# A layer of attention and grouped feed-forward: side jobs, split operations and SyncE's transfers reordered, the maxima's transfers moved to ScalarE

## The chip, the core and the metric

The kernel runs on one core of one Trainium2 chip. The time is device microseconds of one execution. TensorE (PE), VectorE (DVE), ScalarE (ACT) and GpSimd (POOL) compute; SyncE (SP) issues every transfer of the kernel before.

## The reference

The input x has 8 batches of 512 tokens by 128 features. The kernel computes

```
xn  = layernorm(x)
q, k, v = xn @ Wq, xn @ Wk, xn @ Wv            # 16 heads of 8 features
v_r = v @ rope.T                                # rope: 512 positions x 8
att = softmax(q @ k.T / sqrt(8)) @ v_r @ rope   # for each batch and head
ffn = (xn[g] @ W1[g].T + b1[g]) @ W2[g].T + b2[g]   # group g is batch g
out = x + att @ Wo + bo + ffn
```

All of it is in float32. The output has the shape of x.

## The kernel before

**Tiles.** A tile is 128 keys by 512 queries of one head: 8 batches x 16 heads x 4 chunks = 512 tiles. Four heads make a group of 16 tiles; there are 32 groups, four in a batch (group 4b+g is the g-th of batch b). TensorE multiplies each tile twice. `m_tile` (line 275) computes scores with queries on the partitions, from which VectorE takes the row maximum (`reduce_tile`, line 560). `e_tile` (line 286) computes them with keys on the partitions and has the negated maxima among its contraction rows, so that ScalarE can take the exponential straight out of PSUM (`exp_tile`, line 486). `pv` (line 310) multiplies the exponentials by v, four tiles at a time. The m tiles run `LAG` = 26 tiles ahead of the e tiles. Queries and keys are kept as a sum of a high and a low part (`parts`), which GpSimd makes (`split_qk`, lines 678 and 681) and which go through DRAM (`store_q`, `store_k`, `load_stack`) to be laid out as contraction rows in `q_stack` and `k_stack`.

**Visits.** The order is written out by hand, and every engine's program is in visits of three tiles (171 in all; batch b begins with visit ceil(64b/3)). In a visit TensorE does three pairs of an e tile and an m tile; in three visits of four a `pv` follows (visits 1, 5, 9, ... have none); then come, if the tables have them there, the transposition of a group's maxima (`max_transpose`, line 294) and a side job (`side_job`: the projections q, k, v of the next batch, the product W1 W2 as `w12`, the transposed input `xnT`, or half of the output of the batch before, `out0` and `out1`). `MAX_AT` holds the visits of the maxima: 2, 8, 13, 18, 24, 29, 34, 40, ..., thus every sixth or fifth visit. `SIDE_OF` (line 87) holds the side jobs of a batch by their place, the visit counted from the batch's first; it has three rows, which the batches take in turn. ScalarE goes through the same visits: three exponentials, then the copy of `ps_u` where a group ends, the copy of the maxima (`evac_max`), the copy of the side job's result (`evac_side`).

**Rings.** `ps_e` and `ps_m` have three banks each. An e tile, or a transposition of maxima, waits until ScalarE is done with the bank of three slots before it.

**The way of the maxima.** For group G: VectorE reduces 16 tiles; GpSimd splits the result (`split_max`, lines 688 and 691); TensorE transposes it (line 294) and stops there in order if it isn't split yet; ScalarE copies it to `max_rows`; SyncE issues two transfers from there into two rows of each half of `q_stack` (`store_max`, line 819); the first e tile of group G waits for their landing. From the transposition to that e tile there are 5, 6 or 7 other e tiles, by the group.

**The way of the output.** `u` goes to DRAM (`store_u`), comes back as heads and denominators (`load_heads`), VectorE takes reciprocals at place 5 of the next batch, SyncE stores and broadcasts them (`store_rden`, `load_rden`), GpSimd multiplies (`norm`, line 741), and `out0` waits for it on TensorE.

**GpSimd and SyncE** run one list for each batch (lines 757 to 779, and `batch`, lines 852 to 896), in order; a wait in it holds up all that stands behind it. On SyncE, `tiles_done(G)` waits until TensorE has finished group G's e tiles, and `stored(b+1)` until both halves of q and k of the next batch have landed in DRAM; both stand ahead of `load_stack(0)`.

Of the kernel before, what the change touches and what calls it, by code (L numbers as in the profile page):

```python
# [18 lines left out]
GH = 4  # L19
# [56 lines left out]
def max_slot(group):  # L76
# [17 lines left out]
SIDE_AT |= {0: ("xnT", 1), 3: ("k", 1), 5: ("w12", 0)}  # L94
# [11 lines left out]
def build(nc, x, wq, wk, wv, wo, bo, w1, b1, w2t, b2, rope16, headmask, identity, wd, lomask, edge, out):  # L106
    with ExitStack() as ctx:
# [339 lines left out]
        def _(act):  # L447
# [23 lines left out]
            def evac_max(group):  # L471
# [4 lines left out]
                copy(max_rows[:, :], ps_e[0:NP * GH * C, slot % ROUND, 0:P]).then_inc(e_done, 1)  # L476

# [194 lines left out]
        def _(pool):  # L672
# [84 lines left out]
            for b in range(B):  # L757
                split_max(4 * b + 1)
                if b < B - 1:
                    split_qk(b + 1, 0)  # L760
                    split_qk(b + 1, 1)
                split_max(4 * b + 2)
# [3 lines left out]
                if b < B - 1:  # L766
                    pool.wait_ge(side_mm, job("w12", b) + 1)
                    multiply_b1(b + 1)
                if b > 0:
                    norm(b - 1)  # L770
                split_max(4 * b + 3)
                if b + 2 < B:
                    inverse_std(b + 2)
                    normalise(b + 2)
                if b < B - 1:
                    pool.wait_ge(side_evac, job("w12", b + 1) + 1)
                    add_bias(b + 1)
                if b < B - 1:
                    split_max(4 * b + 4)

        @block.sync
        def _(sp):
# [32 lines left out]
            def store_max(group):  # L815
                g = group % NG
                sp.wait_ge(e_done, max_slot(group) + 1)
                for o in range(2):
                    sp.dma_start(q_stack[HALF * o + M_ROWS:HALF * o + E_ROWS, 2 * g:2 * g + 2, :].rearrange(  # L819
                        "k n (c t) -> k (n c) t", c=C).bitcast(F32),  # L820
                                 max_rows[GH * C * o:GH * C * (o + 1), :]).then_inc(max_in[g], 16)

# [29 lines left out]
            def batch(b):  # L852
                last = b == B - 1
                if b > 0:
                    tiles_done(4 * b - 1)
                    load_stack(3)
                    if not last:
                        sp.wait_ge(side_mm, job("w12", b) + 1)
                        load_ffn(b + 1)
                    store_u(b - 1, 3)  # L860
                store_max(4 * b + 1)
                if b > 0:
                    load_heads(b - 1)
                if not last:
# [3 lines left out]
                    store_q(0)  # L868
# [109 lines left out]
```

## Time and profile before

| | us |
|---|---|
| median of 3 runs | 428.01 |
| lowest and highest | 425.16, 428.45 |
| the profiled execution | 426.76 |
| its span, from first to last instruction | 424.9 |

| engine | busy us | share of the span |
|---|---|---|
| TensorE, matmuls | 399.9 | 94% |
| VectorE | 343.9 | 81% |
| ScalarE | 318.9 | 75% |
| GpSimd | 124.3 | 29% |

The table is read from the profile's first part. TensorE's own work fills nearly the whole span, so its idle time, and what ended each piece of it, tells what can be won. The granted clock is full nearly everywhere (mean 0.988), with a few short stretches at half. The times of instructions in the rows further down are microseconds from the start of the span.

### The profile page before, as it was taken

What the parts mean: (1) busy time and instruction counts of PE and PEld (TensorE: products, weight loads), DVE (VectorE), ACT (ScalarE), POOL (GpSimd) and SP (SyncE); (2) the same over time, 40 slices, a digit from 0 to 9 for tenths busy, and PEclk for the clock granted to TensorE, in tenths of its full rate; (3) what the DMA queues carried; (4) which work ended last, traced back from release to release, by engine and by line L of the source; (5) the groups of instructions that cost most, each with busy time, mean ns of one, the idle gap of its engine ahead of it and who ended that gap; (6) DMA issues with size and microseconds to landing.
All of it is one profiled execution on the core that took longest, in us unless ns stands there. A gap on an engine that the chain in (4) does not pass through costs nothing.

```text
span 424.9 us, 7280 instructions
## 1 busy us (share of the span) xinstructions
PE 399.9 (94%) x2534; PEld 185.9 (44%) x2534; DVE 343.9 (81%) x623; ACT 318.9 (75%) x627; POOL 124.3 (29%) x189
## 2 busy tenths in 40 slices
PE   8889989999999899999999999998899989999996
PEld 5454435434453344434443355333454434443433
DVE  2998986979898877999788998898579978899612
ACT  7307876888788766988777887887579877788883
POOL 5172325043411425025420435025140351000100
PEclk9999998999999989999999999999899999999999
DMA  6563551237223461346323461334413451221000
GB/s 167 176 203 117 190 157 53 64 100 254 70 83 109 154 208 25 96 142 216 96 81 109 154 216 51 102 112 172 129 51 109 162 184 58 84 56 59 3 27 25
DMA packets 40712, 49.13 MB, mean 116 GB/s; under 512 B 6650, under 2 KB 23323, under 8 KB 40672
## 3 DMA queue, kind: packets, MB, share of 16 engines
q1 hardware_dynamic: 40676, 48.67, 37.2%
q8 instruction: 20, 0.33, 0.3%
q14 instruction: 16, 0.13, 0.1%
HBM read 27.48 MB, written 20.68 MB: 113 GB/s over the span
## 4 chain that ended last, share of the span: by engine, by line
PE 76%; DMA 9%; ACT 6%; SPq 3%; POOL 2%; DVE 2%; issue 1%; DVEq 0%; POOLq 0%
PE ps_u L310 27%; PE ps_e L286 23%; PE ps_m L275 11%; DMA q_stack<-max_rows 5%; ACT probs L486 4%; PE ps_side L238 3%; PE ps_side L245 2%; PE ps_side L252 2%; PE ps_e L294 2%; PE ps_side L256 1%; SPq L819 1%; DMA k_scratch<-parts 1%; PE ps_side L241 1%; DMA w2T<-in_w2t 1%; DMA k_stack<-k_scratch 1%
## 5 line engine op out<-in xcount | busy, mean ns | idle before, releaser
L560 DVE TENSOR_REDUCE negmax<-ps_m 128x1 f32<-128x512 f32 x512 | 320.1, 683 | 52.2 <-PE ps_m L275 49.4
L486 ACT ACTIVATE probs<-ps_e 128x512 f32<-128x512 f32 x512 | 268.9, 602 | 56.3 <-PE ps_e L286 56.0
L275 PE MATMUL ps_m<-k_stack,q_stack 62*128 62x512 f32 x512 | 184.8, 454 | 2.6 <-DVE k_stack L567 1.3
L286 PE MATMUL ps_e<-q_stack,k_stack 64*128 64x512 f32 x512 | 171.9, 437 | 8.9 <-DMA q_stack<-max_rows 7.9
L310 PE MATMUL ps_u<-probs,v_ones 128*32 128x512 f32 x1024 | 137.2, 608 | 0.2 <-ACT u_sb L449 0.2
L286 PEld LDWEIGHTS ps_e<-q_stack,k_stack 64*128 64x128 f32 x512 | 83.5, 187 | 120.6 <-ACT probs L486 84.3
L275 PEld LDWEIGHTS ps_m<-k_stack,q_stack 62*128 62x128 f32 x512 | 83.1, 186 | 18.1 <-DVE negmax L560 9.1
L688 POOL TENSOR_TENSOR max_parts<-negmax,ones 128x16 fp32r<-128x16 f32 x32 | 7.1, 221 | 165.5 <-DVE negmax L560 165.3
L310 PEld LDWEIGHTS ps_u<-probs,v_ones 128*32 128x32 f32 x1024 | 20.2, 108 | 38.5 <-issue 35.0
L678 POOL TENSOR_TENSOR parts<-qk_f,ones 128x512 fp32r<-128x512 f32 x14 | 14.6, 1040 | 37.6 <-ACT qk_f L449 37.6
L724 POOL TENSOR_SCALAR xn<-x_all,mv,rstd 128x128 f32<-128x128 f32 x28 | 21.9, 794 | 0.7
L449 ACT ACTIVATE max_rows<-ps_e 32x128 f32<-32x128 f32 x32 | 8.5, 264 | 17.6 <-PE ps_e L294 16.6
L449 ACT ACTIVATE u_sb<-ps_u 128x512 f32<-128x512 f32 (+1 forms) x33 | 19.3, 586 | 3.1 <-PE ps_u L310 2.7
L681 POOL TENSOR_TENSOR parts<-qk_f,parts 128x512 fp32r<-128x512 f32 x14 | 17.9, 1280 | 1.1
L294 PE MATMUL ps_e<-ident,max_parts 128*128 128x128 f32 x32 | 10.5, 328 | 6.6 <-POOL max_parts L691 5.9
L294 PEld LDWEIGHTS ps_e<-ident,max_parts 128*128 128x128 f32 x32 | 4.5, 140 | 27.5 <-ACT probs L486 19.4
L741 POOL TENSOR_TENSOR headsn<-heads,rden_all 128x512 f32<-128x512 f32 x7 | 9.0, 1279 | 23.4 <-issue 20.4
L731 POOL TENSOR_TENSOR x_all<-x_all,w12b 128x512 f32<-128x512 f32 x8 | 10.3, 1284 | 17.5 <-ACT w12b L449 17.5
L696 POOL TENSOR_TENSOR b1w<-w2T,b1T 128x512 f32<-128x512 f32 x8 | 8.3, 1040 | 19.4 <-DMA w2T<-in_w2t 9.7
L262 PE MATMUL ps_u<-ones 128*128 128x256 bf16 x79 | 12.4, 315 | 1.0 <-DVE half L624 1.0
L252 PEld LDWEIGHTS ps_side<-w12b,xnT 128*128 128x128 f32 x58 | 8.8, 192 | 8.3 <-issue 8.3
L252 PE MATMUL ps_side<-w12b,xnT 128*128 128x128 f32 x58 | 12.4, 296 | 0.0
(79 smaller groups left out, 218.5 us busy)
## 6 DMA issues: line engine op xcount, KB each, us to landing
q_stack<-q_scratch SPq DMA_DIRECT2D x62, 128.0 KB, 2.5
k_stack<-k_scratch SPq DMA_DIRECT2D x62, 128.0 KB, 2.7
q_scratch<-parts SPq DMA_DIRECT2D x14, 512.0 KB, 3.8
k_scratch<-parts SPq DMA_DIRECT2D x14, 512.0 KB, 3.5
w_sb<-in_w SPq DMA_DIRECT2D x8, 256.0 KB, 3.3
w2T<-in_w2t SPq DMA_DIRECT2D x8, 256.0 KB, 3.6
u_scratch<-u_sb SPq DMA_DIRECT2D x112, 18.0 KB
heads<-u_scratch SPq DMA_DIRECT2D x7, 256.0 KB, 3.4
```

The lines of the kernel that those rows point to most:

```text
L238: return nc.tensor.matmul(bank[:, t0:t1], w, xnT[:, b % 3, t0:t1], start=True, stop=True)
L252: nc.tensor.matmul(cells, xnT[:, b % 3, c * P:(c + 1) * P], w12b[:, b % 3, 0:D], start=True, stop=False)
L275: nc.tensor.matmul(ps_m[:, m % ROUND, :], rows(q_stack, group, i, M_ROWS)[:, c * P:(c + 1) * P], rows(k_stack, group, i, M_ROWS), start=Tr ...
L286: nc.tensor.matmul(ps_e[:, slot % ROUND, :], rows(k_stack, group, i, E_ROWS)[:, c * P:(c + 1) * P], rows(q_stack, group, i, E_ROWS), start ...
L294: nc.tensor.transpose(ps_e[:, slot % ROUND, 0:P], max_parts[:, group % 2, :, :, :, :].rearrange("p o a k n -> p (o a k n)").bitcast(F32), ...
L310: last = nc.tensor.matmul(ps_u[32 * j:32 * j + 32, :], v_ones[:, b % 2, c, GH * g + j, :], probs[:, quarter % 3, j, :], start=(c == 0), st ...
L449: return nc.scalar.activation(dst, src, ACT.Copy)
L486: nc.scalar.activation(probs[:, n // GH % 3, n % GH, :], ps_e[:, E_SLOTS[n] % ROUND, :], ACT.Exp, scale=float(HD) ** -0.5).then_inc(e_done, 1)
L560: nc.vector.tensor_reduce(negmax[:, group % 2, column:column + 1], ps_m[:, m % ROUND, :], AX_X, ALU.max, negate=True).then_inc(m_done, 1)
L678: nc.gpsimd.tensor_tensor(parts[:, o, 0, :], qk_f[:, o, :], ones[:, 0:1].to_broadcast([P, T]), ALU.mult).then_inc(qk_split, 1)
L681: nc.gpsimd.tensor_tensor(parts[:, o, 1, :], qk_f[:, o, :], parts[:, o, 0, :].bitcast(F32), ALU.subtract).then_inc(qk_split, 1)
L724: nc.gpsimd.tensor_scalar(xn[:, c - b * C, :], x_all[:, c * D:(c + 1) * D], mv[:, c:c + 1, 0], rstd[:, c:c + 1], ALU.subtract, ALU.mult).t ...
```

## The change

The tables of side jobs change in two of three rows: for batches 3 and 6 (and 0) k, v, `out0` and `out1` come earlier, at places 3, 5, 9 and 11; for batches 2 and 5 q, k, v, `out0` and `out1` stand at 0, 2, 6, 10 and 12. In batch 0 the table of exceptions keeps the visits of before. `evac_max` on ScalarE now waits for its own copy and issues the two transfers of the maxima itself; SyncE's `store_max` is gone. GpSimd's list has `split_qk` of q ahead of the first `split_max` of the batch, `multiply_b1` ahead of the second, and `inverse_std` and `normalise` ahead of the third. On SyncE `store_k` follows `store_q`, and `load_rden` comes behind `load_stack(0)` and `store_u`.

```
 SIDE_OF = [
-    {1: ("q", 1), 5: ("k", 1), 9: ("v", 1), 13: ("w12", 1), 17: ("xnT", 2), 11: ("out0", -1), 15: ("out1", -1)},
+    {1: ("q", 1), 3: ("k", 1), 5: ("v", 1), 13: ("w12", 1), 17: ("xnT", 2), 9: ("out0", -1), 11: ("out1", -1)},
     {1: ("q", 1), 3: ("k", 1), 7: ("v", 1), 15: ("w12", 1), 19: ("xnT", 2), 11: ("out0", -1), 13: ("out1", -1)},
-    {2: ("q", 1), 6: ("k", 1), 10: ("v", 1), 14: ("w12", 1), 18: ("xnT", 2), 11: ("out0", -1), 13: ("out1", -1)},
+    {0: ("q", 1), 2: ("k", 1), 6: ("v", 1), 14: ("w12", 1), 18: ("xnT", 2), 10: ("out0", -1), 12: ("out1", -1)},
 ]
...
-SIDE_AT |= {0: ("xnT", 1), 3: ("k", 1), 5: ("w12", 0)}
+SIDE_AT |= {0: ("xnT", 1), 5: ("w12", 0), 9: ("v", 1)}
...
                 copy(max_rows[:, :], ps_e[0:NP * GH * C, slot % ROUND, 0:P]).then_inc(e_done, 1)
+                g = group % NG
+                act.wait_ge(e_done, slot + 1)
+                for o in range(2):
+                    nc.scalar.dma_start(q_stack[HALF * o + M_ROWS:HALF * o + E_ROWS, 2 * g:2 * g + 2, :].rearrange(
+                        "k n (c t) -> k (n c) t", c=C).bitcast(F32),
+                                        max_rows[GH * C * o:GH * C * (o + 1), :]).then_inc(max_in[g], 16)
...
             for b in range(B):
+                if b < B - 1:
+                    split_qk(b + 1, 0)
                 split_max(4 * b + 1)
                 if b < B - 1:
-                    split_qk(b + 1, 0)
                     split_qk(b + 1, 1)
-                split_max(4 * b + 2)
                 if b == 0:
                     pool.wait_ge(side_evac, job("w12", 0) + 1)
                     add_bias(0)
-                if b < B - 1:
-                    pool.wait_ge(side_mm, job("w12", b) + 1)
+                if 0 < b < B - 1:
                     multiply_b1(b + 1)
+                split_max(4 * b + 2)
                 if b > 0:
                     norm(b - 1)
-                split_max(4 * b + 3)
+                if b == 0:
+                    pool.wait_ge(side_mm, job("w12", 0) + 1)
+                    multiply_b1(1)
                 if b + 2 < B:
                     inverse_std(b + 2)
                     normalise(b + 2)
+                split_max(4 * b + 3)
                 if b < B - 1:
+                    split_max(4 * b + 4)
                     pool.wait_ge(side_evac, job("w12", b + 1) + 1)
                     add_bias(b + 1)
-                if b < B - 1:
-                    split_max(4 * b + 4)
...
                 if b > 0:
                     tiles_done(4 * b - 1)
                     load_stack(3)
-                    if not last:
-                        sp.wait_ge(side_mm, job("w12", b) + 1)
-                        load_ffn(b + 1)
                     store_u(b - 1, 3)
-                store_max(4 * b + 1)
+                if 0 < b < B - 1:
+                    sp.wait_ge(side_mm, job("w12", b) + 1)
+                    load_ffn(b + 1)
                 if b > 0:
                     load_heads(b - 1)
...
                     store_q(0)
+                    sp.wait_ge(qk_split, 4 * b + 4)
+                    store_k(0)
                 if b > 0:
                     store_rden(b - 1)
-                if not last:
-                    sp.wait_ge(qk_split, 4 * b + 4)
-                    store_k(0)
-                    store_u(b, 0)
-                if b > 0:
-                    load_rden(b - 1)
-                store_max(4 * b + 2)
                 if not last:
                     tiles_done(4 * b)
                     stored(b + 1)
                     load_stack(0)
+                    store_u(b, 0)
+                if b > 0:
+                    load_rden(b - 1)
+                if not last:
                     if b == 0:
                         sp.wait_ge(side_mm, job("w12", 0) + 1)
                         load_ffn(1)
...
```

The first place is GpSimd's list at the start of batch 1 (and alike in each batch up to 6). `parts` is the split of q and then of k, `max_parts` that of a group's maxima, `b1w` the product of `multiply_b1`, `headsn` that of `norm`, and `rstd` and `xn` are written by `inverse_std` and `normalise`. Before:

```order
L688 TENSOR_TENSOR max_parts<-negmax,ones 128x2x8
L691 TENSOR_TENSOR max_parts<-negmax,max_parts 128x2x8
L678 TENSOR_TENSOR parts<-qk_f,ones 128x512
L681 TENSOR_TENSOR parts<-qk_f,parts 128x512
L678 TENSOR_TENSOR parts<-qk_f,ones 128x512
L681 TENSOR_TENSOR parts<-qk_f,parts 128x512
L688 TENSOR_TENSOR max_parts<-negmax,ones 128x2x8
L691 TENSOR_TENSOR max_parts<-negmax,max_parts 128x2x8
L696 TENSOR_TENSOR b1w<-w2T,b1T 128x512
```

With the change, from the same place, the rows of `multiply_b1` left out in the middle:

```order
L684 TENSOR_TENSOR parts<-qk_f,ones 128x512
L687 TENSOR_TENSOR parts<-qk_f,parts 128x512
L694 TENSOR_TENSOR max_parts<-negmax,ones 128x2x8
L697 TENSOR_TENSOR max_parts<-negmax,max_parts 128x2x8
...
L747 TENSOR_TENSOR headsn<-heads,rden_all 128x512
L718 TENSOR_SCALAR rstd<-mv 128x4
L721 TENSOR_TENSOR rstd<-rstd,half 128x4
L730 TENSOR_SCALAR xn<-x_all,mv,rstd 128x128 x4
L694 TENSOR_TENSOR max_parts<-negmax,ones 128x2x8
L697 TENSOR_TENSOR max_parts<-negmax,max_parts 128x2x8
```

The split of q went ahead of the maxima of the batch's second group (4b+1). The last pair of `max_parts` shown is that of its fourth group (4b+3); before, it stood right behind `headsn` and ahead of `rstd`.

The second place is SyncE's list from the stores of q (`q_scratch`) on, in batch 1. Before:

```order
L799 DMA q_scratch<-parts 256x1x512 x2
L841 DMA r_scratch<-rden 128x64
L804 DMA k_scratch<-parts 128x1024 x2
L829 DMA u_scratch<-u_sb 9x512 x4
L845 DMA rden_all<-r_scratch 128x1x512
L819 DMA q_stack<-max_rows 2x8x128 x2
L786 DMA q_stack<-q_scratch 32x2x512 x2
L786 DMA k_stack<-k_scratch 32x2x512 x2
```

With the change:

```order
L807 DMA q_scratch<-parts 256x1x512 x2
L812 DMA k_scratch<-parts 128x1024 x2
L841 DMA r_scratch<-rden 128x64
L794 DMA q_stack<-q_scratch 32x2x512 x2
L794 DMA k_stack<-k_scratch 32x2x512 x2
L829 DMA u_scratch<-u_sb 9x512 x4
L845 DMA rden_all<-r_scratch 128x1x512
```

The broadcast of the reciprocals (`rden_all`) moved behind the stack's loads, and the transfers of the maxima went to ScalarE's list, where they stand thus:

```order
L449 ACTIVATE max_rows<-ps_e 32x128
L480 DMA q_stack<-max_rows 2x8x128 x2
L492 ACTIVATE probs<-ps_e 128x512 x3
L449 ACTIVATE qk_f<-ps_side 128x512
L492 ACTIVATE probs<-ps_e 128x512 x6
```

Here (group 1) they stand between the copy of the maxima and the next visit's exponentials.

## Rows read from the trace of the kernel before

**Rows 1.** TensorE's waits over the span: waiter, releaser, us in total, times, longest us.

```profile
PE ps_e L286 <- DMA q_stack<-max_rows: 7.9, 11, 2.0
PE ps_e L294 <- POOL max_parts L691: 5.9, 3, 2.7
PE ps_side L245 <- DVE y L589: 1.3, 2, 0.7
```

**Rows 2.** SyncE's issues of the maxima, by line: duration ns min/median/max, first and last start.

```profile
L819 SPq DMA_DIRECT2D q_stack<-max_rows x64: 610/621/761, 29.4 to 402.3; - x64
```

**Rows 3.** Timelines of ScalarE, GpSimd, TensorE, SyncE, batch 1: start us, us, instruction.

```profile
88.11 0.60 ACT L449 ACTIVATE qk_f<-ps_side 128x512 f32<-128x512 f32 x1 [0.91 <-PE ps_side L238]
89.90 1.28 POOL L681 TENSOR_TENSOR parts<-qk_f,parts 128x512 fp32r<-128x512 f32 x1
89.84 0.33 PE L294 MATMUL ps_e<-ident,max_parts 128*128 128x128 f32 x1
90.50 1.29 SPq L819 DMA_DIRECT2D q_stack<-max_rows  x2
90.64 1.57 ACT L486 ACTIVATE probs<-ps_e 128x512 f32<-128x512 f32 x3 [0.16 <-PE ps_e L286]
93.11 0.49 PE L286 MATMUL ps_e<-q_stack,k_stack 64*128 64x512 f32 x1 [0.31 <-DMA q_stack<-max_rows]
```

**Rows 4.** Timelines of GpSimd and TensorE where the maxima were split late.

```profile
147.21 0.22 POOL L688 TENSOR_TENSOR max_parts<-negmax,ones 128x16 fp32r<-128x16 f32 x1
147.50 0.22 POOL L691 TENSOR_TENSOR max_parts<-negmax,max_parts 128x16 fp32r<-128x16 f32 x1
147.87 0.30 PE L294 MATMUL ps_e<-ident,max_parts 128*128 128x128 f32 x1 [1.64 <-POOL max_parts L691]
64.30 0.45 PE L294 MATMUL ps_e<-ident,max_parts 128*128 128x128 f32 x1 [2.65 <-POOL max_parts L691]
```

**Rows 5.** Timeline of TensorE, batch 3.

```profile
185.16 0.33 PE L294 MATMUL ps_e<-ident,max_parts 128*128 128x128 f32 x1
187.89 0.39 PE L286 MATMUL ps_e<-q_stack,k_stack 64*128 64x512 f32 x1
198.86 1.16 PE L241 MATMUL ps_side<-wv_sb,xnT 128*128 128x128 f32 x8
```

**Rows 6.** Timelines of SyncE and GpSimd, batch 1.

```profile
97.88 0.91 SPq L804 DMA_DIRECT2D k_scratch<-parts  x2
103.63 0.81 SPq L786 DMA_DIRECT2D q_stack<-q_scratch  x2
105.06 1.28 POOL L741 TENSOR_TENSOR headsn<-heads,rden_all 128x512 f32<-128x512 f32 x1 [3.00 <-DMA rden_all<-r_scratch]
107.97 1.35 SPq L829 DMA_DIRECT2D u_scratch<-u_sb  x4
```

**Rows 7.** Transfers by line: KB each, median us from issue to landing.

```profile
k_scratch<-parts SPq DMA_DIRECT2D x14, 512.0 KB, 3.5
w2T<-in_w2t SPq DMA_DIRECT2D x8, 256.0 KB, 3.6
rden_all<-r_scratch SPq DMA_DIRECT2D x7, 256.0 KB, 3.3
```

**Rows 8.** Timelines of GpSimd and TensorE at group 7's maxima, batch 1.

```profile
110.37 0.19 POOL L712 TENSOR_SCALAR rstd<-mv 128x4 f32<-128x4 f32 x1
111.78 3.13 POOL L724 TENSOR_SCALAR xn<-x_all,mv,rstd 128x128 f32<-128x128 f32 x4
111.25 0.33 PE L294 MATMUL ps_e<-ident,max_parts 128*128 128x128 f32 x1
```

**Rows 9.** The granted clock, from the page (40 slices), and stretches: PE, PEld, DVE, ACT, POOL busy, PEclk.

```profile
PEclk9999998999999989999999999999899999999999
64.04:67.45 3.41, 3.15 (x15) 2.86 (x17) 0.00 (x0) 0.65 (x2) 3.13 (x6) 0.50 0.03 10
149.37:152.78 3.41, 3.41 (x18) 1.03 (x14) 2.55 (x5) 2.24 (x5) 1.06 (x3) 0.50 0.70 236
```

More of the change, by code:

```diff
@@ L813, in tiles_done @@
                 sp.wait_ge(e_ready, E_SLOTS[GROUP * (group + 1) - 1] + 1)
[L815 to L821, printed above, removed]
             def store_u(b, g):
@@ L887, in batch @@
                     store_u(b, 1)
-                store_max(4 * b + 3)
+                if b > 0:
+                    store_y(b - 1)
                 if not last:
@@ L892, in batch @@
                     store_u(b, 2)
-                if b > 0:
-                    store_y(b - 1)
-                if not last:
-                    store_max(4 * b + 4)
             x_rows = x.rearrange("b (c p) d -> p (b c) d", p=P)
@@ L932, in _ @@
             sp.dma_start(x_sb[:, 2 * C:4 * C, :], x_rows[:, 2 * C:4 * C, :]).then_inc(x_more[0], 16)
-            store_max(0)
             sp.dma_start(x_sb[:, 4 * C:B * C, :], x_rows[:, 4 * C:B * C, :]).then_inc(x_more[1], 16)
```

## The prediction

> **What bounds the kernel now.** The summary of busy time comes first: TensorE works for 94% of the span, so only its idle time and its clock can be won, and whatever delays it is lost. Next, TensorE's waits, some 22 us in all. Three kinds are touched by the change [rows 1]: 7.9 us for the landing of maxima, 5.9 us for GpSimd's split of maxima, 1.3 us for the bank of `out1`. The clock is the third view [rows 9]: it dips in three of 40 slices. Each dip is a stretch of 3.41 us at half of full speed (1.2 GHz) that begins during or shortly after one of TensorE's long waits. With TensorE busy for 3.15 to 3.41 us of it, a stretch costs 1.6 to 1.7 us at most; I take 1.5. The timelines come last, because what counts is who is ready when TensorE comes to a group's transposition. I call the start of that transposition T and count from it, since nearly all other work is tied to TensorE's visits and moves with them.
>
> **What it removes.**
> - SyncE's lateness. Of the 7.9 us, five waits of 0.3 to 0.6 us (2.5 us together) occur though SyncE issued at once, as in [rows 3]: transposition at 89.84, issue at 90.50, e tile at 93.11, hence T + 3.27 at the earliest. These stay. The other 5.4 us come after SyncE was busy with q, k or u and go.
> - k and v of batches 3 and 6, q, k and v of batches 2 and 5 come earlier. So the split of k no longer stands ahead of group 10's and group 22's maxima, which cost 1.64 us each [rows 4]: 3.3 us.
> - `out1` no longer sits just ahead of `w12`: 1.3 us [rows 1].
>
> Together 10.0 us.
>
> **What it adds: the split of q ahead of maxima.** In [rows 3] the copy of q ends at 88.71 and its split, made right after, at 91.18: 2.47 us. The maxima of group 5 had been split by then, and T is 89.84. Now their split follows: 0.51 us from its start at 147.21 to its end at 147.72 [rows 4], and TensorE starts 0.15 us after that (147.87). So T becomes 88.71 + 2.47 + 0.51 + 0.15 = 91.84, 2.0 us late. Nothing covers this, since TensorE goes in order. The q job stands at place 1 and T at place 2 in batches 0, 1, 3, 4 and 6, and the timeline gives 1.9 to 2.0 for each: 9.8 us. In batches 2 and 5 q is at place 0, one short visit more ahead; the copy, 2.47, 0.51 and 0.15 together still end some 0.6 us late: 1.2 us. Together 11.0 us.
>
> **The transfers on ScalarE.** An issue takes SyncE 0.62 us [rows 2], two 1.29 to 1.31 us. No row shows one on ScalarE. The bounds are 0 and, if nothing catches up, 32 x 1.31 = 42 us; I take SyncE's duration, the nearest row, with ScalarE standing still for it. It then issues from T + 0.66 to T + 1.97, and three exponentials of 1.57 us [rows 3] end at T + 3.55. They began at T + 0.80 before. The third e tile of the visit after next needs the last bank: without another wait it goes at T + 2.73 (185.16 to 187.89 in [rows 5]), now at about T + 3.6. Six groups (4, 10, 16, 22, 28, 30) have a visit with `pv` and no side job there: 0.8 us each. In fourteen groups the e tile waited until T + 3.27 anyway, or a side job hides most of it, with its copy on ScalarE added: 0.3 us each. In the other twelve a side job on TensorE hides all. 4.8 + 4.2 = 9.0 us. If that cover went, each group would pay 0.8.
>
> A rule speaks for this move. The Trainium skill, "Perfetto Trace Analysis", section "DMA Optimizations", says that spreading issues over the engines that can issue may help where descriptor generation is the bottleneck; SyncE was late for six groups, so it applies here in part. By it alone this term would be 0 and the sum 445.
>
> **The output's chain on SyncE.** `load_rden` now stands behind `load_stack(0)`, thus behind the landing of k in DRAM. Counted from T of group 4b+1 in batches 1 and 4 (k at place 3): TensorE ends the k job at 2.2, ScalarE's exponentials at 3.55, its copy of k at 4.15, the split at 6.6; the second store is issued at 7.1 (0.91 for two [rows 6]) and lands at 10.6 (3.5 [rows 7]); four loads, 0.81 for two [rows 6], to 12.35; `store_u`, 1.35 [rows 6], to 13.75; `rden_all` lands at 17.1 (3.3 [rows 7]); `norm`, 1.28 [rows 6], ends at 18.5.
> - Then GpSimd does `inverse_std` and `normalise`, from 110.37 to 114.91 in [rows 8], 4.54 us, ahead of group 4b+3's maxima: with 0.51 and 0.15 they are ready at 23.7. TensorE would be there at 111.25 - 89.84 = 21.4, and 0.4 later with the terms above. Wait 1.9, twice: 3.8 us.
> - In batches 3 and 6 k comes after one visit with `pv`, but ScalarE sets its copy, so the same clock holds: `norm` is seen at 18.5 after T of group 4b+1. `out0` now stands where v stood, at 198.86 - 185.16 = 13.7 [rows 5], plus the v job that moved ahead of it, 1.0: 14.7. Wait 3.8, twice: 7.6 us. Before, `out0` was two visits and more later and `rden_all` left before the stack's loads.
> - Batches 2 and 5 store k visits earlier, and batch 7 loads no stack: nothing.
>
> In batch 0 `multiply_b1` still waits for its load before group 3's maxima, which cost 2.65 us [rows 4]. The load is issued some 4 us sooner, 4.54 us of `normalise` step ahead of the maxima: 0.6 us more.
>
> **The clock.** Now there are ten waits of 1.9 us or more: five for q, two of 1.9, two of 3.8, and batch 0's. Before, the waits of 2.65 and 1.98 us and one of three near 1.6 us had a half-speed stretch. I take the three longest and half of the other seven, 6.5 stretches against 3: 3.5 x 1.5 = 5.2 us.
>
> **Sum.** 11.0 + 9.0 + 3.8 + 7.6 + 0.6 + 5.2 - 10.0 = 27.2 us on the profiled execution's 426.76: **454 us**. That execution is 1.3 us below the median of 428.01.
>
> **Rivals.**
> - The output's chain isn't late: k lands sooner, or the copy of k isn't held back. For it: 18.5 against 14.7 rests on two landings. Against: 3.8 us is more than both could give. Without 3.8 + 7.6 and some 2.5 stretches (3.7): 439. Chance 0.17.
> - The issue on ScalarE costs nothing: 454 - 9 = 445. For it: no row shows it. Against: SyncE's issues stand one behind the other at 0.62. Chance 0.13.
> - Not slower: q's copy comes early enough that its split is over by T, in place of the maxima's idle wait, and the chain behind it, which begins at the next copy, is in time too. It decides at a copy that ends 3.1 us before T (2.47 + 0.51 + 0.15); [rows 3] have 1.13. Then only ScalarE's 9.0 and 0.6 stand against 10.0 and two stretches (3.0): 426.8 - 3.4 = 423. Chance 0.12, split around 1% below.
> - ScalarE doesn't catch up, because it works for 75% of the span and its queue grows at each group: midway between 9 and 42 for that term gives 454 + 16 = 470. Against: a group lasts some 11.7 us (span over 32 groups, start and end taken off) and its work with the issues 10.7. Chance 0.08. The Trainium skill, "Perfetto Trace Analysis", section "DMA Instruction — HWDGE (DVE, Sync)", counts into an issue's duration the wait for a generator that two sequencers share; by that, issues that meet SyncE's would be longer than 0.62.
>
> **Numbers.** The forecast has 0.50, its own range 445 to 463: the q term is firm within 1 us, ScalarE's may be 5 to 14, the chain's 8 to 14, the clock's 2 to 9. The range of 8 in 10 takes in the rivals at 439 and 445 and leaves out 423 and 470: **436 to 466**. About 1% is what a measurement of this kernel can tell from no change: faster by more than that 0.05, within it 0.08, slower 0.87.
>
> **What would show it.** In the profile after: TensorE's wait for `max_parts` in five to nine places, 1.9 us each, with the split of q just ahead on GpSimd; a wait of `out0` for `headsn` of 3 to 4 us in batches 3 and 6; issues of 0.6 us on ScalarE with nothing beside them; e tiles waiting for exponentials 0.3 to 0.8 us after most groups; no late issue of maxima; six or seven half-speed stretches. Wrong would be the forecast if T of group 5 weren't late, or if ScalarE's issues were much shorter.

## The result: 466 us, slower by 9%

| | before | after |
|---|---|---|
| median, us | 427.32 | 466.25 |
| lowest and highest, us | 425.16, 428.45 | 463.93, 469.23 |
| profiled execution and its span, us | 426.76, 424.9 | 469.23, 467.4 |
| mean granted clock of the profiled execution | 0.988 | 0.951 |

The ratio is 1.092, with an interval of 1.084 to 1.100. That is 38.9 us at the medians, where 27.2 were forecast. The profiled execution after is the slowest of four, so its trace shows 42.5 us more span than that of before. Two of the experiments below (`x2_chain_undone`, `y2_tables_alone`) were profiled in a disturbed execution; of those two only single waits are read, and their medians without that execution are 452.62 and 423.95 us.

First the summary of busy time of the changed kernel, then two of its 40-slice strips.

```profile
PE 419.0 (90%) x2534; PEld 188.0 (40%) x2534; DVE 344.3 (74%) x623; ACT 316.4 (68%) x627; POOL 123.9 (26%) x189
PE   8898978989898999986999897989999859998996
PEclk9879997989999999989799898999999999998999
```

TensorE did the same 2534 matmuls. Its idle time (span less busy) rose from 25.0 to 48.4 us, and its busy time from 399.9 to 419.0. The second part is matmuls at half clock, and matmuls that run in single file where they ran in pairs, as the experiments show. TensorE's waits, to be read against [rows 1], are waiter, releaser, us in total, times, longest us.

```profile
PE ps_e L294 <- POOL max_parts L697: 18.6, 10, 3.5
PE ps_side L252 <- POOL headsn L747: 10.8, 4, 4.9
PE ps_e L286 <- ACT probs L492: 9.1, 20, 1.4
PE ps_e L286 <- DMA q_stack<-max_rows: 1.5, 2, 0.8
```

Before, the third of these kinds was small:

```profile
PE ps_e L286 <- ACT probs L486: 1.0, 5, 0.2
```

The landing of maxima is nearly gone from the list (7.9 to 1.5), as are the split of k ahead of groups 10 and 22 (3.3) and the wait of `out1` (1.3). Waits for exponentials rose by 8.1 us; the experiments come back to them. Three other things stand out. The first is the split of q. These are the timelines of ScalarE, GpSimd and TensorE at group 5 (start us, us, instruction), the place of [rows 3]:

```profile
97.29 0.60 ACT L449 ACTIVATE qk_f<-ps_side 128x512 f32<-128x512 f32 x1 [0.92 <-PE ps_side L238]
99.08 1.26 POOL L687 TENSOR_TENSOR parts<-qk_f,parts 128x512 fp32r<-128x512 f32 x1
100.60 0.22 POOL L697 TENSOR_TENSOR max_parts<-negmax,max_parts 128x16 fp32r<-128x16 f32 x1
100.97 0.45 PE L294 MATMUL ps_e<-ident,max_parts 128*128 128x128 f32 x1 [1.87 <-POOL max_parts L697]
```

The copy of q ends at 97.89, its split at 100.34, the maxima's at 100.82, and TensorE has stood still for 1.87 us. Five groups wait 1.82 to 1.88 us, two (batches 2 and 5) 0.87: 11.05 us.

The second is the output's chain. In batch 3, T of group 13 is 201.71; here are ScalarE, SyncE, GpSimd and TensorE from there to `out0` of batch 2's rows:

```profile
202.34 1.28 ACTq L480 DMA_DIRECT2D q_stack<-max_rows  x2
203.66 1.58 ACT L492 ACTIVATE probs<-ps_e 128x512 f32<-128x512 f32 x3 [1.35 <-PE ps_e L286]
206.44 0.60 ACT L449 ACTIVATE qk_f<-ps_side 128x512 f32<-128x512 f32 x1 [1.20 <-PE ps_side L238]
209.54 0.83 SPq L812 DMA_DIRECT2D k_scratch<-parts  x2
214.49 0.80 SPq L794 DMA_DIRECT2D q_stack<-q_scratch  x2
217.75 0.56 SPq L845 DMA_DIRECT2D rden_all<-r_scratch  x1
221.48 1.26 POOL L747 TENSOR_TENSOR headsn<-heads,rden_all 128x512 f32<-128x512 f32 x1 [7.21 <-issue]
222.89 0.76 PE L252 MATMUL ps_side<-w12b,xnT 128*128 128x128 f32 x2 [4.90 <-POOL headsn L747]
```

The order is the forecast one: k's store, the stack's loads behind its landing, `rden_all` last, `norm`, then TensorE. But `norm` ends at T + 21.0, not 18.5, and the wait is 4.90, not 3.8. A first part of the lateness shows in the third row: ScalarE's copy of k ends at T + 5.3 instead of 4.15, and it waited 1.20 us for TensorE, not for its own exponentials. TensorE ran the k job at half clock, as the next table says. A second part is the landing of k: the second of its two stores is issued at 209.93 and lands at 214.41, 4.5 us later, where 3.5 were taken. TensorE comes to `out0` at T + 16.3, not 14.7, so that only 1.1 us of the lateness is seen as a longer wait.

The third is the clock. Windows of the granted clock, three of the nine half-speed stretches: stretch, its length, busy us and instructions of PE, PEld, DVE, ACT and POOL, then PEclk, DMA share and GB/s.

```profile
70.24:77.07 6.83, 5.51 (x25) 3.36 (x25) 1.89 (x3) 2.22 (x5) 1.10 (x3) 0.50 0.02 5
203.36:206.78 3.42, 3.42 (x12) 1.00 (x6) 1.03 (x2) 1.92 (x4) 0.00 (x0) 0.50 0.61 222
220.43:227.26 6.83, 4.37 (x18) 2.81 (x22) 1.53 (x3) 1.57 (x3) 5.50 (x7) 0.50 0.03 5
```

The first begins inside group 3's wait of 3.47 us, the second 1.65 us after group 13's wait, the third inside that of `out0`. The nine together last 44.4 us at 1.2 GHz, 13 times the shortest of 3.41, against three times before (10.2 us, [rows 9]); 10.2 of the 44.4 are a stretch at 19 to 29 us, which came and went from kernel to kernel for no reason that the edits give.

On ScalarE, an issue takes what it took SyncE [rows 2] (duration ns min/median/max, first and last start):

```profile
L480 ACTq DMA_DIRECT2D q_stack<-max_rows x64: 620/621/1255, 33.1 to 444.6; - x64
```

### The profile page after: what moved, and what is told of

It is laid out like the page before. It is cut to its first block, busy times and chain, and to the rows that moved or that the text cites. A ratio compares the mean times of both kernels' runs of the same rounds, so it can differ in the third digit from the quotient of the medians.

```text
span 467.4 us, 7274 instructions
## 1 busy us (share of the span) xinstructions
PE 419.0 (90%) x2534; PEld 188.0 (40%) x2534; DVE 344.3 (74%) x623; ACT 316.4 (68%) x627; POOL 123.9 (26%) x189
## 4 chain that ended last, share of the span: by engine, by line
PE 55%; POOL 12%; ACT 9%; issue 9%; DMA 7%; ACTq 4%; SPq 2%; DVE 2%; POOLq 0%; DVEq 0%
PE ps_e L286 18%; PE ps_u L310 17%; PE ps_m L275 7%; ACT probs L492 5%; DMA k_scratch<-parts 4%; ACTq L480 4%; POOL parts L687 3%; POOL parts L684 3%; PE ps_side L238 2%; PE ps_side L252 2%; POOL xn L730 2%; PE ps_side L245 2%; ACT qk_f L449 2%; PE ps_e L294 2%; PE ps_side L256 1%
## 5 line engine op out<-in xcount | busy, mean ns | idle before, releaser
L275 PE MATMUL ps_m<-k_stack,q_stack 62*128 62x512 f32 x512 | 193.7, 467 | 1.7 <-DVE k_stack L573 1.3
L286 PE MATMUL ps_e<-q_stack,k_stack 64*128 64x512 f32 x512 | 183.2, 451 | 10.9 <-ACT probs L492 9.1
L286 PEld LDWEIGHTS ps_e<-q_stack,k_stack 64*128 64x128 f32 x512 | 86.1, 190 | 136.4 <-ACT probs L492 103.0
L310 PE MATMUL ps_u<-probs,v_ones 128*32 128x512 f32 x1024 | 139.2, 616 | 0.2 <-ACT u_sb L449 0.2
L275 PEld LDWEIGHTS ps_m<-k_stack,q_stack 62*128 62x128 f32 x512 | 86.1, 192 | 13.8 <-DVE negmax L566 7.3
L294 PE MATMUL ps_e<-ident,max_parts 128*128 128x128 f32 x32 | 10.5, 329 | 19.1 <-POOL max_parts L697 18.6
L252 PE MATMUL ps_side<-w12b,xnT 128*128 128x128 f32 x58 | 14.2, 331 | 10.8 <-POOL headsn L747 10.8
L252 PEld LDWEIGHTS ps_side<-w12b,xnT 128*128 128x128 f32 x58 | 10.1, 217 | 19.3 <-issue 19.3
L262 PE MATMUL ps_u<-ones 128*128 128x256 bf16 x79 | 13.9, 342 | 1.0 <-DVE half L630 1.0
L702 POOL TENSOR_TENSOR b1w<-w2T,b1T 128x512 f32<-128x512 f32 x8 | 8.3, 1040 | 19.8 <-ACT b1T L449 11.7
L449 ACT ACTIVATE qk_f<-ps_side 128x512 f32<-128x512 f32 x14 | 8.4, 602 | 7.3 <-PE ps_side L238 7.0
```

Of the source, the lines that this page charges most:

```text
L252: nc.tensor.matmul(cells, xnT[:, b % 3, c * P:(c + 1) * P], w12b[:, b % 3, 0:D], start=True, stop=False)
L275: nc.tensor.matmul(ps_m[:, m % ROUND, :], rows(q_stack, group, i, M_ROWS)[:, c * P:(c + 1) * P], rows(k_stack, group, i, M_ROWS), start=Tr ...
L286: nc.tensor.matmul(ps_e[:, slot % ROUND, :], rows(k_stack, group, i, E_ROWS)[:, c * P:(c + 1) * P], rows(q_stack, group, i, E_ROWS), start ...
L294: nc.tensor.transpose(ps_e[:, slot % ROUND, 0:P], max_parts[:, group % 2, :, :, :, :].rearrange("p o a k n -> p (o a k n)").bitcast(F32), ...
L310: last = nc.tensor.matmul(ps_u[32 * j:32 * j + 32, :], v_ones[:, b % 2, c, GH * g + j, :], probs[:, quarter % 3, j, :], start=(c == 0), st ...
L449: return nc.scalar.activation(dst, src, ACT.Copy)
```

## The experiments

The expectations weigh mainly two theories. By one, each of the four parts costs what the prediction gave it, and the rest of the miss is the clock behind the long waits. By the other, the issues on ScalarE cost more than 9 us.

### The split of q after the maxima

```
             for b in range(B):
-                if b < B - 1:
-                    split_qk(b + 1, 0)
                 split_max(4 * b + 1)
                 if b < B - 1:
+                    split_qk(b + 1, 0)
                     split_qk(b + 1, 1)
```

> The changed kernel with one thing undone: GpSimd splits the maxima of group 4b+1 ahead of q again. Theory A (waits, and the clock that falls after them): the seven waits for maxima that are split late (1.8 to 1.9 us five times, 0.9 twice, 11.0 in all) go, and with them about three of the half-speed stretches at 1.5 us: 466 - 15 = 451 us, from 447 to 455. Theory B (the clock has nothing to do with the waits): 466 - 11 = 455 with as many half-speed stretches as before this edit. Theory C (the waits hide others behind them, the output's chain above all, which then becomes longer by as much): 460 or more, and out0 waits 6 us in place of 4.9.

Measured: 457.53 us (454.82 to 459.96), 1.071 of the kernel before (1.062 to 1.080). So 9 us came back, where 15 were expected. TensorE's waits:

```profile
PE ps_side L252 <- POOL headsn L747: 11.7, 4, 4.8
PE ps_e L286 <- ACT probs L492: 10.5, 22, 1.4
PE ps_e L294 <- POOL max_parts L697: 6.9, 2, 4.9
```

The seven waits for q's split (11.05) are gone, but 3.7 us of them came back as other waits: 1.4 at group 3, 1.4 for exponentials, 0.9 at `out0`. Group 3 now waits 4.9 us, where it was 3.5: TensorE comes to it 3.0 us sooner (65.1 against 68.1), and `multiply_b1`, which stands ahead of its maxima and waits for the load of `w2T`, begins only 1.6 us sooner (61.8 against 63.4). The clock stayed at 0.954 to 0.962. In the profiled execution the half-speed stretches last 34.1 us in place of 44.4, and 20.5 of these lie at the waits of group 3 and of `out0` in batches 3 and 6, which this edit leaves.

### The output's chain as before

```
                 if not last:
+                    store_u(b, 0)
+                if b > 0:
+                    load_rden(b - 1)
+                if not last:
                     tiles_done(4 * b)
                     stored(b + 1)
                     load_stack(0)
-                    store_u(b, 0)
-                if b > 0:
-                    load_rden(b - 1)
-                if not last:
```

> The changed kernel with one thing undone: SyncE issues store_u of the batch's first group and the broadcast of the reciprocals ahead of load_stack(0) again. Theory A: the broadcast leaves some 4.4 us sooner, so out0's waits of 4.9 us in batches 3 and 6 fall to about 0.5, those of 0.7 and 0.2 go, and the maxima of groups 7 and 19 (2.0 us late) are in time: 14.9 us of waits, and some four half-speed stretches (6 us): 466 - 20 = 446 us, from 441 to 451. Theory B (the clock doesn't depend on waits): 451. Theory C (the chain is late for another reason, such as GpSimd's own order or late reciprocals): out0 still waits over 3 us, 460 or more.

Measured: 452.93 us (450.59 to 461.05), 1.059 (1.049 to 1.068): 13 us less than the change, where 20 were expected. Its waits:

```profile
PE ps_e L294 <- POOL max_parts L697: 13.9, 8, 2.8
PE ps_side L252 <- POOL headsn L747: 3.9, 2, 1.9
```

`out0` waits 3.9 us in place of 10.8, and the waits of groups 7 and 19 are gone; the waits for the split of q stay. The mean granted clock, between 0.945 and 0.967 in the change's executions, is 0.973 to 0.977 here.

### Both orders undone

The two edits above in one kernel. What is left of the change are the tables, ScalarE's issues and some smaller moves that no run isolates: `multiply_b1`, `inverse_std` and `normalise` ahead of maxima and `split_max(4b+4)` ahead of `add_bias` on GpSimd, `load_ffn` and `store_y` in other places on SyncE.

> The changed kernel with both orders undone: maxima of group 4b+1 split ahead of q, and store_u and the broadcast of the reciprocals ahead of load_stack(0); ScalarE's issues, the tables and the rest of the change stay. Each alone gave -9 and -14 us. Theory A (the waits are separate places of one chain on TensorE, so they add): 466 - 9 - 14 = 443 us, from 438 to 447, and most half-speed stretches are gone, with what is left being ScalarE's 17, batch 0's longer wait and the clock. Rival (one of them only hid the other, so that together they give no more than the larger): 450 or more.

Measured: 435.1 us (433.9 to 438.57), 1.020 (1.014 to 1.026). The two orders together cost 31 us, more than 9 + 13; 23 were expected. TensorE's waits:

```profile
PE ps_e L286 <- ACT probs L492: 11.9, 23, 1.4
PE ps_side L252 <- POOL headsn L747: 3.4, 2, 1.7
PE ps_e L294 <- POOL max_parts L697: 0.9, 1, 0.9
```

The waits for GpSimd fell from 29.4 (18.6 + 10.8) to 4.3, while those for exponentials rose by 2.8: 22 us. The clock is 0.984 to 0.992, with one half-speed stretch in the profiled execution, 6.8 us near the start. The other 9 us of the 31 came with this higher clock. The profiled executions show where the two edits help each other. TensorE's idle time falls by 7.8 us with the first alone and by 21.0 with both, its busy time by 6.6 and 13.4. The wait at group 3 is 3.5 us in the change, 4.9 with the first edit, 2.8 with the second and 0.9 with both.

With the chain undone SyncE also issues `load_ffn(1)` sooner: `multiply_b1` begins at 59.1 us with both edits, at 61.8 with the first alone and at 63.4 in the change. Each single edit left long waits with their stretches; both together left no wait over 1.8 us.

What remains over the kernel before is 8 us (435.1 against 427.04). `y1_scalar_issues_alone` (+11.7) and `y2_tables_alone` (-3.8), below, add up to 7.9, so the smaller moves cost nothing that shows.

### The long waits filled with spare matmuls

TensorE does extra transposes into a free bank right before eight of the transpositions that wait, and 40 before `out0` of batches 3 and 6; nothing uses their output.

```
+                if group in FILL:
+                    begin(sum(at < MAX_AT_OF[group] for at in SIDE_AT))
+                    keep_warm(ps_side[:, :], FILL[group])
                 pe.wait_ge(max_split, 2 * group + 2)
...
                     if name == "out0":
+                        if b in (2, 5):
+                            keep_warm(bank, 40)
                         pe.wait_ge(norm_done, b + 1)
```

> The changed kernel with all its orders and waits kept, and TensorE kept at work in its ten longest waits: ahead of eight late transpositions 14 to 28 spare matmuls into the side jobs' bank, ahead of out0 in batches 3 and 6 forty of them. They compute nothing that is used. The waits stay as long, but TensorE is busy in them. Theory A: the half-speed stretches that follow these waits go (9 of some 13 x 3.41 us in the profiled execution), and the time falls by 8 to 14 us to 452 to 458, with a mean granted clock of 0.985 or more. Theory B (the clock falls for another reason): 466 and the same clock of 0.95 to 0.97. If the spare work only pushes real work back: over 468.

Measured: 461.39 us (458.17 to 463.01), 1.082 (1.072 to 1.092). The clock rose to 0.980 to 0.993 as intended, and the time fell by 5 us only (from 466.25, and from 467.12 when the change ran again), with intervals that overlap. In the two profiled executions the difference is 11.0 us, for 37.6 us less at half speed (44.4 against 6.8): 1.0 us for each 3.41, not 1.5. The spare matmuls cost little themselves: no interval from one T to the next grew by more than 0.4 us. So the clock cost some 5 us at the medians and 11 in the profiled execution; the expectation had 8 to 14. The clock alone doesn't explain the miss.

### ScalarE's issues alone

The kernel before, with the statements of the change that let ScalarE issue the transfers, and without `store_max`.

> The kernel before with one thing of the change: ScalarE issues the transfers of the maxima, SyncE's issues of them are gone; all orders of before stay. Theory A (an issue holds ScalarE for 0.62 us and the third exponential of the next visit is 0.3 to 0.8 us late): +9.0 for ScalarE, -5.4 for SyncE's lateness (and -1 for the e tiles that waited until T + 3.27 and are now counted with ScalarE's 9), with three or four half-speed stretches: 427 + 3 = 430 us, from 427 to 434. Theory B (the missing 12 us of the forecast are ScalarE's issues): 438 or more. Theory C (the issue costs nothing): 422.

Measured: 440.67 us (439.14 to 443.0), 1.032 (1.024 to 1.040): 11.7 us more than before at the medians (14 by the ratio), where the prediction's prices give about 3. TensorE's waits, against [rows 1]:

```profile
PE ps_e L286 <- ACT probs L492: 12.2, 24, 1.4
PE ps_e L286 <- DMA q_stack<-max_rows: 4.0, 4, 1.5
PE ps_e L294 <- POOL max_parts L697: 3.3, 2, 1.6
```

The net of 11.7 hides a gain: 3.9 us less for the landing of maxima and 2.6 less for GpSimd, since SyncE now issues the loads of batch 0's `w2T` sooner. The move itself thus costs 11.7 + 3.9 + 2.6 = 18 us; the mean clock, 0.980 to 0.988, is about that of the kernel before beside it (0.976 to 0.991). The issues are where the miss is. The waits for landings that are left are those of groups 2, 14, 26 and 29. Their first e tile goes at T + 4.45 to 5.11, though the issue starts at T + 0.66, where before, after as prompt an issue, it went at T + 3.26 to 3.29 (groups 5, 8, 17, 20 and 29, the five prompt ones that waited). Group 29 has that prompt issue in both kernels; SyncE, ScalarE and TensorE there, before (T at 380.73) and with ScalarE issuing (T at 392.22):

```profile
381.39 1.28 SPq L819 DMA_DIRECT2D q_stack<-max_rows  x2
383.47 0.60 SPq L837 DMA_DIRECT2D heads<-u_scratch  x1
384.00 0.49 PE L286 MATMUL ps_e<-q_stack,k_stack 64*128 64x512 f32 x1 [0.60 <-DMA q_stack<-max_rows]
```

```profile
392.29 0.60 SPq L836 DMA_DIRECT2D heads<-u_scratch  x1
392.88 1.28 ACTq L480 DMA_DIRECT2D q_stack<-max_rows  x2
396.67 0.79 PE L286 MATMUL ps_e<-q_stack,k_stack 64*128 64x512 f32 x1 [0.83 <-DMA q_stack<-max_rows]
```

SyncE's 256 KB load went behind the maxima in its list and now goes ahead of them, and the e tile goes 1.2 us later. In the other three groups, too, SyncE issues loads between 1.7 us ahead of T and 1.5 behind it. That these loads hold the maxima up is the likely reason; no run moved them alone.

### One transfer on each engine

The kernel before; `evac_max` issues the first half of the maxima, and SyncE's `store_max` the second.

```
+                g = group % NG
+                act.wait_ge(e_done, slot + 1)
+                for o in (0,):
+                    nc.scalar.dma_start(...)
...
-                for o in range(2):
+                for o in (1,):
                     sp.dma_start(...)
```

> The kernel before, with one of the two transfers of the maxima issued by ScalarE and the other by SyncE. Both issued by ScalarE cost 12 us net. Theory A (the loss is the time that ScalarE stands still, beyond the slack that its three banks give, 1.31 us then and 0.65 now): each group's loss falls from about 0.8 to about 0.2 us, 429 + 2 = 431 us, from 428 to 434. Theory B (any transfer on ScalarE's queue costs, for instance since it lands later beside SyncE's bulk): 437 or more.

Measured: 431.29 us over 10 executions (428.05 to 435.66), 1.007 (1.003 to 1.012). The waits for exponentials are 1.9 us in 7 places, against 12.2 in 24 with both. Net of what SyncE gains, one transfer for each group on ScalarE costs 3 us and two cost 11.7: the second adds some three times what the first does, as it would if the first used up most of the slack. These are ScalarE and SyncE where they issue at the same moment:

```profile
77.57 0.27 ACT L449 ACTIVATE max_rows<-ps_e 32x128 f32<-32x128 f32 x1
77.86 0.62 ACTq L480 DMA_DIRECT2D q_stack<-max_rows  x1
77.86 0.65 SPq L825 DMA_DIRECT2D q_stack<-max_rows  x1
```

In 26 groups the two start together. There ScalarE's takes 0.62 us at the median and SyncE's 0.64, and all but one of the 52 stay under 0.77 (the first of ScalarE's took 1.50); one behind the other, the second would take some 1.24. The prediction weighed a rule of the Trainium skill ("Perfetto Trace Analysis", "DMA Instruction — HWDGE (DVE, Sync)") on a generator that two sequencers share; between ScalarE and SyncE these rows show no such wait, and the measurement decides.

### The tables alone

The kernel before, with the new tables of side jobs and nothing else.

> The kernel before with one thing of the change: the tables of side jobs, all lists of GpSimd and SyncE and the issues of the maxima as before. Theory A: the waits for GpSimd at groups 10 and 22 (1.64 each) go, those of w12 for out1's bank (0.67 each) and the late issues at groups 10, 14 and 22 (3.4 together) too, and two half-speed stretches (3); out0 in batches 3 and 6 waits about 1 us for its norm: 429 - 9 = 420 us, from 417 to 424. Rival (out0 at place 9 is too early whatever the lists are): it waits 4 us or more twice, 428 or more.

Measured: 424.35 us (421.4 to 460.79), 0.985 (0.976 to 0.993): 4 us less than before at the medians, where 9 were expected. In the one profiled execution, whose mean clock was 0.749, `out0` of batches 3 and 6 waits for `norm` twice:

```profile
PE ps_side L252 <- POOL headsn L741: 2.8, 2, 1.5
PE ps_e L286 <- DMA q_stack<-max_rows: 1.6, 3, 0.6
```

The tables are a small gain. The waits that they were to remove, 3.3 us for the split of k and 1.3 for the bank of `out1`, are not among this execution's; `out0` at place 9 gives part of it back.

### The tables, `out0` late enough, and one early load

The kernel before with the new tables, but `out0` and `out1` of batches 3 and 6 at 11 and 15 as before; in batch 0 `load_ffn(1)` goes ahead of the maxima of group 2.

```
+    {1: ("q", 1), 3: ("k", 1), 5: ("v", 1), 13: ("w12", 1), 17: ("xnT", 2), 11: ("out0", -1), 15: ("out1", -1)},
...
                     store_u(b, 0)
+                    if b == 0:
+                        sp.wait_ge(side_mm, job("w12", 0) + 1)
+                        load_ffn(1)
                 if b > 0:
                     load_rden(b - 1)
                 store_max(4 * b + 2)
```

> A version meant to beat both: the kernel before with k and v earlier in batches 3 and 6 (out0 and out1 stay at 11 and 15), q, k, v, out0 and out1 earlier in batches 2 and 5 as in the change, and in batch 0 the load of W1 and W2 issued ahead of the second group's maxima, so that multiply_b1 is done before the third group's are there. Theory A: the tables give 9 us as above and no wait of out0, the early load takes away the wait of 2.65 us at group 3 and the half-speed stretch behind it (1.3): 429 - 14 = 415 us, from 411 to 420. Rival (the clock takes the gain back, since TensorE is then limited by its own stretches at half speed at other places): 423 or more.

Measured: 417.17 us (414.91 to 418.47), 0.970 (0.963 to 0.977). It is faster than both kernels, with TensorE busy for 97% of the span. Which part of the gain over the tables alone is the early load's was not measured. Its largest wait is the landing of maxima that [rows 3] show, 3.8 us in 7 places.

### That kernel, with ScalarE issuing

> The version with tables and early load (417 us), and ScalarE issuing both transfers of the maxima in place of SyncE. There SyncE's lateness costs next to nothing, since TensorE waits 3.8 us for landings in all and five of these seven waits come with a prompt issue. Theory A (ScalarE's issues cost some 17 us by themselves, 0.8 us and more in most groups, whatever else is in the kernel): 417 + 17 - 2 = 432 us, from 428 to 436. Rival (in the kernel before they cost that much only beside its other waits): 426 or less.

Measured: 442.55 us (441.2 to 444.99), 1.035 (1.030 to 1.041), 25 us more than without ScalarE's issues, and 10 more than expected. The two kernels differ in nothing else, so the interval from one group's T to the next can be compared one by one, for 31 intervals. Five of them (those that follow groups 0, 2, 14, 26 and 29) hold a half-speed stretch and add 14.2 us together. The other 26 add 13.7 us, 0.53 each, hence some 16 us for all. The five hold 11.6 us beyond that: waits of 1.5 to 1.6 us stand ahead of three of the stretches (two for the landing of maxima, one whose end the profile doesn't explain), waits of 1.4 for exponentials ahead of the other two. The forecast had 9 / 32 = 0.28. By the group whose maxima are sent:

| group | forecast | measured, us |
|---|---|---|
| 4, 10, 16, 22, 28, 30 (`pv`, no side job) | 0.8 | 0.86, 0.65, 0.85, 0.35, 0.87, 0.80 |
| 12, 24 | 0 or 0.3 | 1.23, 1.26 |
| 9, 21 | 0 or 0.3 | 0.98, 0.96 |
| 3, 5, 6, 8, 11, 15, 17, 18, 20, 23, 27 | 0 or 0.3 | 0.29 to 0.62 |
| 1, 7, 13, 19, 25 | 0 or 0.3 | 0.01 and less |

The second line in rows, group 12: TensorE and ScalarE first with SyncE issuing, then with ScalarE issuing.

```profile
169.10 0.33 PE L294 MATMUL ps_e<-ident,max_parts 128*128 128x128 f32 x1 [0.21 <-ACT probs L486]
171.84 0.50 PE L286 MATMUL ps_e<-q_stack,k_stack 64*128 64x512 f32 x1
172.19 0.63 PE L286 MATMUL ps_e<-q_stack,k_stack 64*128 64x512 f32 x2
170.05 0.58 ACT L449 ACTIVATE xnT<-ps_side 128x512 f32<-128x512 f32 x1
170.53 1.54 ACT L486 ACTIVATE probs<-ps_e 128x512 f32<-128x512 f32 x3
```

```profile
179.78 0.33 PE L294 MATMUL ps_e<-ident,max_parts 128*128 128x128 f32 x1 [0.21 <-ACT probs L492]
183.33 0.50 PE L286 MATMUL ps_e<-q_stack,k_stack 64*128 64x512 f32 x1 [0.73 <-ACT probs L492]
183.82 0.49 PE L286 MATMUL ps_e<-q_stack,k_stack 64*128 64x512 f32 x1
184.31 0.50 PE L286 MATMUL ps_e<-q_stack,k_stack 64*128 64x512 f32 x1
180.87 1.28 ACTq L480 DMA_DIRECT2D q_stack<-max_rows  x2
182.19 0.60 ACT L449 ACTIVATE xnT<-ps_side 128x512 f32<-128x512 f32 x1 [1.35 <-issue]
182.68 3.04 ACT L492 ACTIVATE probs<-ps_e 128x512 f32<-128x512 f32 x6
```

The issues hold up the copy of the side job and then the exponentials. The first e tile of the visit after next goes at T + 3.55 instead of T + 2.74, 0.73 of it idle. Then the three tiles take their banks one at a time as each exponential ends (0.49 us apart) where they took 0.35 and less. This second half stands in the profile as busy time of TensorE, not as a wait. Over the 26 intervals the 13.7 us are 6.5 of idle and 7.3 of busy time, with no half-speed stretch among them. A table of waits alone shows 12.8 us for exponentials in 23 places for this kernel (1.2 in 6 without ScalarE's issues), and so less than the issues cost.

### The change again

> The changed kernel itself, so that it stands beside the others on one chip and its clock is seen in more runs. Theory A (its excess over the forecast of 454 is 8 us of ScalarE's issues and 5 of the clock, both lasting): 464 to 468 us with a mean granted clock of 0.95 to 0.97. Rival (the first measurement was of an unusual chip): below 460.

Measured: 467.12 us (461.97 to 475.72), 1.083 (1.071 to 1.094), with clocks of 0.945 to 0.967. The time repeats within 1 us at the median.

## Why the prediction was wrong

The direction and the main mechanisms were right; the size was 12 us short, and 466.25 lies just outside the range. Term by term, in us (removed terms negative):

| term | forecast | measured | from |
|---|---|---|---|
| split of q ahead of maxima | 11.0 | 11.05 | waits of seven groups |
| ScalarE's issues | 9.0 | 16 to 18 | `y6_best_scalar_issues`, `y1_scalar_issues_alone` |
| groups 7 and 19 behind `norm` | 3.8 | 4.1 | waits 2.02 and 2.08 |
| `out0` of batches 3 and 6 | 7.6 | 10.8 | 4.90, 4.92, and two shorter |
| batch 0 | 0.6 | 0.8 | wait 3.47 against [rows 4] |
| clock | 5.2 | 5 to 11 | `x3_filled_waits`, medians and profiled executions |
| removed | -10.0 | -11.0 | 6.4 + 3.3 + 1.3 |
| sum | 27.2 | 37 to 45 | 38.9 between the medians, 42.5 between the profiled executions |

- **The step that failed is the term "transfers on ScalarE".** Its price for one issue, 0.62 us with ScalarE standing still, was right, and so was its choice against the bound 0. Its sorting of the groups was not. The six groups without a side job paid about the 0.8 given to them (0.65 to 0.87, and one 0.35). The other 26 were given 0 or 0.3, on average 0.16, because a side job on TensorE would hide the lateness, its copy adding little. The 20 of them that can be read paid 0.47 on average, and up to 1.26: a copy on ScalarE queues behind the issues as the exponentials do, and lateness that survives one visit reaches the next. The own range of "5 to 14" for this term was too narrow, while its upper bound, 42, was never approached; the rival at 470, "ScalarE doesn't catch up", sized that term 16 higher and is also not what happened: each group starts with the lateness of the last one mostly paid, and the cost per interval doesn't grow over the kernel.
- **The chain was late by more than forecast.** The sequence was right, but T + 4.15 for the end of k's copy took a k job at full clock. It ran at half speed after the wait for q's split, and the copy ended at T + 5.3: 1.1 of the 2.5 us by which `norm` was late. Another 1.0 is the landing of k, 4.5 us from its issue and not 3.5. The waits and the clock were summed as independent terms; here one feeds the other. The three undo experiments show that the two orders don't add up either: 9 + 13 apart, 31 together.
- **The q term held in each part**: a copy, a split and a maxima's split one behind the other, 1.82 to 1.88 us in five groups and 0.87 in two.
- **The clock term came out right at the median partly by luck.** It was 6.5 stretches of 3.41 us at 1.5 us each, against 3 before. The profiled execution had 13 times 3.41, in nine stretches (three times 3.41 are the stretch near the start), at 1.0 us each: twice the number at two thirds of the price, and 11 us in that execution.
- **The removed waits** went as forecast, with 1.0 us more. Where ScalarE issues, though, landings are later at groups 2 and 29 (1.5 us of waits are left), which the forecast didn't have.
- Of the rivals, "the issue on ScalarE costs nothing" (445) fell with `y1_scalar_issues_alone`. By the rule of the Trainium skill that was weighed there ("Perfetto Trace Analysis", "DMA Optimizations"), spreading issues may help where descriptor generation is the bottleneck; in `y1_scalar_issues_alone` it removed 3.9 us of waits for the landing and cost 18, since the engine that took them over had a visit's e tiles waiting for it.

What stays open is the clock's part. The intervals of the kernels compared in `x3_filled_waits` overlap, and in the profiled execution of the change the clock took more than at the median. With the other terms as in the table, the 38.9 us between the medians less 5 for the clock leave 18 for ScalarE's issues, and the 42.5 between the profiled executions less 11 leave 16: both lie where the experiments put that term, and it is firm within some 3 us only. That the issues cost as much beside the change's other waits as in a kernel without them isn't shown: the change's waits for exponentials rose by 8.1 us, those of `y1_scalar_issues_alone` by 11.2.

## What to carry to other kernels

Cost an issue that is moved to a computing engine as that engine's own time, and follow it through every instruction queued there until the lateness is paid: the copy of a side job counts as much as the work that TensorE waits for. In a list in program order, keep the shortest work that TensorE waits for (0.5 us of maxima) ahead of the longest that can wait (2.5 us of a split). And take the good part alone: the tables of this change, with `out0` left late and one load issued sooner, gave 417 us, 3% under the kernel before.

## What the runs showed of the hardware

- An issue of this shape takes 0.62 us on ScalarE as on SyncE, and where the two engines issue at the same moment 0.62 and 0.64 at the median of 26.
- Removing waits raised the clock, and raising the clock by filling the waits gave back a part of what removing them did (5 us at the medians, 11 between profiled executions, against 31 with both orders undone). A half-speed stretch cost 1.0 us for each 3.41 us of it.
- Transfers that leave SyncE's list lose their place ahead of its bulk loads: at group 29, issued as promptly as before, the maxima let their e tile go at T + 4.45 and not at T + 3.27, with a 256 KB load now issued ahead of them. That the load is the cause is inferred.
- A wait for a bank can hide in busy time. TensorE's e tiles are 0.49 us apart, each busy all the while, where the bank of each comes free one exponential after the last; 7.3 of 13.7 us stood there.
